# Query projection moved into the attention stage, output bias added once there, and VectorE/GpSimd work exchanged in the state-space stage

### What is the reference?

```python
x = x + cross_attention(layernorm(x), ctx)     # q = ln(x) @ wq.T + bq, 16 heads of 32; ends with out @ wo.T + bo
x = x + mamba_and_mlp(layernorm(x))            # dt = softplus(...); h = exp(dt*A)*h + dt*B*u; y = sum_n h*C
x = x + experts(layernorm(x))
```

### Which lines change?

`project_queries` is gone as a block. Its work opens `cross_attention`, in buffers that lie idle there at that time; x is loaded into two buffers, each batch of a group has a turn bank of its own, and the turn of group i + 1 stands between the second and the third product group of group i. The split of the key and value weights and of the first context block stands between the groups on VectorE. GpSimd adds the output bias to x after the layer norm has read it, and the sum is stored to DRAM (`x_scratch`); `mamba` reads that in place of x, and its own additions of the bias are gone.

In `mamba`, the rounded sum `(e + 1) - 1` of the softplus is made by GpSimd (after units 28 and 31) in place of VectorE (after units 25 and 27). In the front, VectorE makes the rounding error, the two sums of the first half of dt and the first dt*u, which GpSimd made. The front's two head projections write to two PSUM banks, and the first SiLU half waits for two of the four convolutions.

```diff
-def project_queries(nc, x, wq_t, bq, q_dram):
...
+        wq = v_sb[:, 2 * chunks:3 * chunks, :]
+        q_out = v_sb[:, 3 * chunks:4 * chunks, :].rearrange("p b (g t) -> p b g t", t=queries)
+        wq_hi, wq_lo = (k_lo[:, n, :].rearrange("p (k o) -> p k o", o=width) for n in range(2))
...
+        turned_ps, q_ps = scores[:, 0:group, :], scores[:, group:group + 2, :]
...
+            load_x(0)
+            sp.dma_start(wq, wq_t.rearrange("(k p) o -> p k o", p=P)).then_inc(wq_loaded, 16)
+            load_x(1)
...
+            load(0, 0)
+            for i in range(q_steps):
+                sp.wait_ge(bo_added, i + 1)
+                sp.dma_start(x_out_v[i], x_sb[i % 2]).then_inc(x_stored, 16)
+                if i + 2 < q_steps:
+                    sp.wait_ge(x_stored, (i + 1) * 16)
+                    load_x(i + 2)
+                store_queries(i)
+                if i == 0:
+                    sp.wait_ge(q_stored, 16)
+                    sp.dma_start(q_raw[:], q_dram[0]).then_inc(q_loaded, 16)
...
+            for i in range(q_steps):          # GpSimd
+                pool.wait_ge(moments_ready, i + 1)
+                pool.tensor_tensor(rstd[:], moments[:, :, 1], eps[:], ALU.add).then_inc(rstd_ready, 1)
...
+                pool.wait_ge(xn_ready, i + 1)
+                pool.tensor_tensor(x_sb[i % 2], x_sb[i % 2], bo_rows.unsqueeze(1).to_broadcast([P, group, width]),
+                                   ALU.add).then_inc(bo_added, 1)
...
+            normalise(0)                      # VectorE
+            dve.wait_ge(wq_loaded, 16)
+            dve.tensor_copy(wq_hi, wq).then_inc(wq_high, 1)
+            low_queries(0)
+            dve.wait_ge(wq_high, 1)
+            dve.tensor_tensor(wq_lo, wq, wq_hi.bitcast(F32), ALU.subtract).then_inc(wq_low, 1)
+            normalise(1)
+            low_queries(1)
+            split_weights(0, wk_loaded, wk_hi, wk_lo)
+            normalise(2)
+            low_queries(2)
+            split_weights(1, wv_loaded, wv_hi, wv_lo)
+            normalise(3)
             high_part(0, 0)
-            split_weights(0, wk_loaded, wk_hi, wk_lo)
-            split_weights(1, wv_loaded, wv_hi, wv_lo)
+            low_queries(3)
...
+            turn_queries(0)                   # TensorE
+            for i in range(q_steps):
+                project_queries(i, 0)
+                project_queries(i, 1)
+                if i + 1 < q_steps:
+                    turn_queries(i + 1)
+                project_queries(i, 2)
+                project_queries(i, 3)
...
             def rounding_error(j, h):         # mamba, GpSimd
+                pool.wait_ge(exp_ready, j * 2 + h + 1)
+                pool.tensor_tensor(pool_wait_taker[:], zeros[:, 0:1], zeros[:, 0:1], ALU.add)
+                pool.tensor_scalar(e_round[h], e_neg[h], 1.0, -1.0, ALU.add, ALU.add).then_inc(rounded, 1)
                 pool.wait_ge(rounded, j * 2 + h + 1)
                 pool.tensor_tensor(e_neg[h], e_neg[h], e_round[h], ALU.subtract).then_inc(low_ready, 1)
...
             def front(j, par):
-                add_bo(j)
                 norm_rstd(j)
...
-                rounding_error(j, 0)
-                make_dt(j, par, 0)
-                make_dt_u(j, par, 0)
-                rounding_error(j, 1)
...
-                    if not last and m == POOL_BO:
-                        add_bo(j)
...
             def silu_u(j, par):
-                act.wait_ge(x_taken, (j + 1) * pairs)
                 for h in range(2):
+                    act.wait_ge(x_taken, j * pairs + (h + 1) * (pairs // 2))
...
+            def first_dt(j, par):             # VectorE, in its front, after rounding_error(j, 0) and (j, 1)
+                dve.wait_ge(log_ready, j * 2 + 1)
+                dve.tensor_tensor(dt_half(par, 0), dt_half(par, 0), e_round[0], ALU.add).then_inc(log_added, 1)
+                dve.wait_ge(log_added, j * 2 + 1)
+                dve.tensor_tensor(dt_half(par, 0), dt_half(par, 0), e_neg[0], ALU.add).then_inc(dt_ready, 1)
+                dve.wait_ge(dt_ready, j * 2 + 1)
+                dve.wait_ge(u_ready, j + 1)
+                dve.tensor_tensor(dt_u[:, 0:2, :], dt[:, par, 0:2, :], u[:, par, 0:2, :], ALU.mult
+                                  ).then_inc(dt_u_ready, 1)
...
                     if m in DVE_CONV:
                         convolve(j, 1 - par, DVE_CONV.index(m))
-                    if m in DVE_M:
-                        round_sum(j, DVE_M.index(m))
...
-                ins = pe.matmul(work[:, 2, :], attn[:, b, g, :], wo[:, g, :], start=(g == 0),
+                ins = pe.matmul(work[:, 2 - b if first else 2, :], attn[:, b, g, :], wo[:, g, :], start=(g == 0),
                                     stop=(g == chunks - 1))
```

More of the change, by code:

```diff
@@ L39, in leave @@
         self.base, self.n = 0, before + per_iteration * iterations
-def project_queries(nc, x, wq_t, bq, q_dram):
[L47 to L201, removed]
-                pe.wait_ge(xn_lo_ready, (i + 1) * group + 2)
-                pe.wait_ge(weights_split, 2)
-                for g in range(chunks):
-                    if g >= 2:
-                        pe.wait_ge(q_ready, i * chunks + g - 1)
-                    cols = slice(g * P, (g + 1) * P)
-                    for n, (w, a) in enumerate(((wq_hi, xn_hi), (wq_lo, xn_hi), (wq_hi, xn_lo))):
-                        for k in range(chunks):
-                            ins = pe.matmul(q_ps[:, g % 2, :], w[:, k, cols], a[:, k, :],
-                                            start=(n == 0 and k == 0), stop=(n == 2 and k == chunks - 1))
-                    ins.then_inc(product_ready, 1)
-            run_steps(pe, body)
@@ L218, in cross_attention @@
-def cross_attention(nc, ctx_t, wk_t, wv_t, bk, bv, q_dram, attn_dram, heads):
+def cross_attention(nc, x, wq_t, bq, ctx_t, wk_t, wv_t, bk, bv, bo, q_dram, attn_dram, x_dram, heads):
     batches, width, keys = ctx_t.shape
@@ L238, in cross_attention @@
     PROJ, MAX = 1, 3
+    group = 4
+    q_steps = batches // group
+    T = group * queries
+    assert q_steps == 4 and x.shape == (batches, queries, width)
     with ExitStack() as ctx:
@@ L264, in cross_attention @@
         ones_f = sb("ones_f", [P, hd])
-        bk_sb, bv_sb = sb("bk_sb", [P, chunks]), sb("bv_sb", [P, chunks])
+        bk_sb, bv_sb, bq_sb = sb("bk_sb", [P, chunks]), sb("bv_sb", [P, chunks]), sb("bq_sb", [P, chunks])
+        eps, minus_half = sb("q_eps", [P, group]), sb("q_minus_half", [P, group])
+        wait_taker = sb("q_wait_taker", [P, 1])
+        stats, moments = sb("q_stats", [P, group, 6]), sb("q_moments", [P, group, 2])
+        rstd = sb("q_rstd", [P, group])
+        wq = v_sb[:, 2 * chunks:3 * chunks, :]
+        q_out = v_sb[:, 3 * chunks:4 * chunks, :].rearrange("p b (g t) -> p b g t", t=queries)
+        wq_hi, wq_lo = (k_lo[:, n, :].rearrange("p (k o) -> p k o", o=width) for n in range(2))
+        xn_hi = [k_hi[:, par, :].rearrange("p (k t) -> p k t", t=T) for par in range(2)]
+        xn_lo = [k_hi[:, 2 + par, :].rearrange("p (k t) -> p k t", t=T) for par in range(2)]
+        x_sb = [probs[:, 2 * par:2 * par + 2].rearrange("p n j d -> p (n j) d") for par in range(2)]
+        xn = prob_sums[:]
+        bo_rows = out_sb[:].rearrange("p g t -> p (g t)")
         scores = ctx.enter_context(nc.psum_tensor("scores", [P, BANKS, QW], F32))
         misc = scores[:, 0, :]
+        turned_ps, q_ps = scores[:, 0:group, :], scores[:, group:group + 2, :]
         proj = scores[:, PROJ:PROJ + 2, :]
@@ L288, in cross_attention @@
         attn_ready, attn_stored = sem("attn_ready"), sem("attn_stored")
+        wq_loaded, x_loaded = sem("q_weights_loaded"), [sem("q_x_even_loaded"), sem("q_x_odd_loaded")]
+        wq_high, wq_low = sem("q_weights_high"), sem("q_weights_low")
+        stats_ready, moments_ready, rstd_ready = sem("q_stats_ready"), sem("q_moments_ready"), sem("q_rstd_ready")
+        xn_ready, turned = sem("q_xn_ready"), sem("q_turned")
+        xn_hi_ready, xn_lo_ready = sem("q_xn_hi_ready"), sem("q_xn_lo_ready")
+        product_ready, q_ready = sem("q_product_ready"), sem("q_ready")
+        q_stored = sem("q_stored")
+        bo_loaded, bo_added, x_stored = sem("q_bo_loaded"), sem("q_bo_added"), sem("q_x_stored")
         block = ctx.enter_context(nc.Block())
         ctx_v = ctx_t.rearrange("b (k p) s -> b p k s", p=P)
+        x_v, x_out_v = (t.rearrange("(s b) t d -> s t b d", b=group) for t in (x, x_dram))
+        q_v = q_dram.rearrange("(s b) p g t -> s p b g t", b=group)
         def block_cols(s):
@@ L311, in load, with load_x, store_queries @@
                 sp.dma_start(c_raw[:], ctx_v[b, :, :, block_cols(s)]).then_inc(ctx_loaded, 16)
-            load(0, 0)
+            def load_x(i):
+                sp.dma_start(x_sb[i % 2], x_v[i]).then_inc(x_loaded[i % 2], 16)
+            def store_queries(i):
+                sp.wait_ge(q_ready, (i + 1) * chunks)
+                sp.dma_start(q_v[i], q_out).then_inc(q_stored, 16)
+            load_x(0)
```

(167 more changed lines are left out.)

### What did one profiled run look like?

One profiled execution on the slowest core, in us unless ns is written; L12 is line 12 of the kernel. 1 busy time (PEld: TensorE's weight loads), 2 busy tenths in 40 slices (PEclk: granted clock), 3 DMA queues, 4 the chain that ended last, 5 costly groups with the idle time before them and its releaser, 6 DMA issues. The chain is left out here.

```text
span 4181.1 us, 85247 instructions
## 1 busy us (share of the span) xinstructions
PE 3875.4 (93%) x34816; PEld 2803.6 (67%) x34816; DVE 2889.5 (69%) x3028; ACT 1712.3 (41%) x3437; POOL 1166.0 (28%) x546
## 2 busy tenths in 40 slices
PE   6899999999999999999999978888888888599998
PEld 4677777777777777777777755454445543288776
DVE  3576676667667666766776656999999999764433
ACT  2144234324423432442343235666666666322221
POOL 0110110111011011101111106766786678420000
PEclk8999999999999999999999988999999999899999
DMA  2110101011010101001010021110211011120000
GB/s 106 61 37 25 44 27 37 32 36 36 27 44 27 37 32 36 31 31 44 27 35 34 24 100 56 52 56 14 61 56 56 19 52 46 58 86 25 30 20 16
DMA packets 92165, 175.02 MB, mean 42 GB/s; under 512 B 7825, under 2 KB 12305, under 8 KB 91826
## 3 DMA queue, kind: packets, MB, share of 16 engines
q1 hardware_dynamic: 91826, 169.88, 12.5%
HBM read 148.63 MB, written 21.23 MB: 41 GB/s over the span
## 5 line engine op out<-in xcount | busy, mean ns | idle before, releaser
L353 POOL TENSOR_TENSOR c_lo<-c_raw,c_hi 128x2048 fp32r<-128x2048 f32 x64 | 294.6, 4604 | 1991.0 <-DVE c_hi L413 1991.0
L963 POOL TENSOR_TENSOR b_drive<-b_dt_u,b_bc 128x1024 f32<-128x1024 f32 x256 | 601.4, 2358 | 256.6 <-PE b_y L1371 256.3
L464 DVE TENSOR_TENSOR prob_sums<-prob_sums,probs 128x1024 f32<-128x1024 f32 x480 | 566.7, 1222 | 113.7 <-ACT probs L385 113.7
L1371 PE MATMUL b_y<-b_drive,b_ident 128*128 128x512 f32 x1024 | 504.8, 620 | 146.0 <-DVE b_drive L1236 145.8
L437 DVE TENSOR_REDUCE max_parts<-scores 128x2 f32<-128x1024 f32 x512 | 602.1, 1219 | 40.5 <-PE scores L561 40.5
L385 ACT ACTIVATE probs<-scores 128x512 f32<-128x512 f32 x1024 | 529.1, 604 | 213.6 <-PE scores L592 213.6
L1225 DVE TENSOR_TENSOR_SCAN b_decay<-b_decay,b_drive 128x1024 f32<-128x1024 f32 x256 | 585.8, 2288 | 29.8 <-POOL b_drive L963 21.5
L429 DVE SCALAR_TENSOR_TENSOR k_lo<-scores,bk_sb,k_hi 128x512 fp32r<-128x512 f32 x256 | 192.3, 751 | 552.8 <-ACT k_hi L370 552.8
L1371 PEld LDWEIGHTS b_y<-b_drive,b_ident 128*128 128x128 f32 x1024 | 187.2, 193 | 388.3 <-DVE b_drive L1236 232.0
L370 ACT ACTIVATE k_hi<-scores,bk_sb 128x512 fp32r<-128x512 f32 x256 | 176.3, 689 | 627.9 <-PE scores L513 627.9
L1103 ACT ACTIVATE b_decay<-b_dt,b_a 128x254 f32<-128x254 f32 x1024 | 425.0, 461 | 0.4
(11 more groups left out here) (217 smaller groups left out, 6306.8 us busy)
## 6 DMA issues: line engine op xcount, KB each, us to landing
c_raw<-in_ctx SPq DMA_DIRECT2D x64, 1024.0 KB, 5.0
b_bc<-bc_scratch SPq DMA_DIRECT2D x128, 256.0 KB, 4.3
q_x<-in_x SPq DMA_DIRECT2D x4, 1024.0 KB, 6.4
q_scratch<-q_out SPq DMA_DIRECT2D x4, 1024.0 KB, 4.6
q_raw<-q_scratch SPq DMA_DIRECT2D x16, 256.0 KB, 2.6
attn_scratch<-attn_out_sb SPq DMA_DIRECT2D x16, 256.0 KB, 2.0
b_attn<-attn_scratch SPq DMA_DIRECT2D x8, 512.0 KB, 6.2
b_x<-in_x SPq DMA_DIRECT2D x8, 512.0 KB, 7.3
```

What stands on the lines that cost most here:

```text
L353: pool.tensor_tensor(c_lo[:, slot], c_raw[:], c_hi[:, slot].bitcast(F32), ALU.subtract).then_inc(c_lo_ready, 1)
L464: dve.tensor_tensor(part, part, probs[:, u % 4], ALU.add).then_inc(summed, 1)
L963: pool.tensor_tensor(drive[:, m % 4], dt_u[:, 2 * p:2 * p + 2, :].unsqueeze(1).to_broadcast([P, SG, 2, T]), bc[:, g, 0].unsqueeze(2).to_br ...
L1371: ins = pe.matmul(y_ps[:], ident[:], drive[:, m % 4, s].rearrange("p c t -> p (c t)"), start=False, stop=(g == groups - 1 and s == SG - 1) ...
```

### How fast was the old version?

| what | value |
|---|---|
| time, median of 3 runs | 4182.89 us (4180.56 to 4186.31) |
| the profiled execution's own time | 4183.24 us |
| its span | 4181.1 us |
| mean granted TensorE clock in it | 0.981 |
| busy: PE / DVE / ACT / POOL | 3875.4 / 2889.5 / 1712.3 / 1166.0 us |
| GpSimd drive, 256 of 128x1024 | 601.4 us, 2358 ns each |
| VectorE scan, 256 of 128x1024 | 585.8 us, 2288 ns each; idle before them 29.8 us |
| VectorE product with C, 256 of 128x1024 | 313.1 us, 1223 ns each |

### Faster or slower?

Run time stayed within half a per cent, down by 0.43%.

| | before | after |
|---|---|---|
| time, median of 6 runs each | 4183.23 us (4175.92 to 4190.40) | 4165.18 us (4163.76 to 4166.66) |
| ratio of after to before | | 0.9957, 95% interval 0.9946 to 0.9968 |
| span of the profiled execution | 4181.1 us | 4162.3 us |

What follows compares the result with a forecast made beforehand. Three stretches bound otherwise: TensorE's wait before the first key product, GpSimd's chain in the front, GpSimd nearly without a pause in the steps. 4183 - 30 - 7 + 8 = 4154 us, range 4138 to 4170.

Steps and rivals of the forecast that it cites:

- dearest rounding: State-space steps: upper end assumed for one rounding on GpSimd, 2.35 us, the time of a two-input pass of 1024.
- smallest opening: Start of the kernel: least gain allowed for the opening, 22 us, if a third x group comes late.
- Opening: Up to the first key product: loads and weight splits go under the query products; near 83 us, about 30 us earlier.
- The feared late x group: Opening, query products: a third x group that comes late would leave a gain of 22 us.
- Front of the state-space stage: Before the first scan: VectorE's faster passes give 5 us, second head bank and SiLU halves about 2 more; 7 in sum.
- The second bank and the SiLU halves: Front of the state-space stage: second head projection bank and split SiLU give about 2 us more.
- Steps: Seven state-space steps: roundings of about 1.2 us on GpSimd delay a scan about 1.1 us a step; 8 us lost.
- the rival with 2.8 us: Steps: each GpSimd rounding costs 2.8 us, all 5.6 land on unit 3's scan, 39 us lost, 4185 us; slower 0.03.
- unit 3's scan: Each step, VectorE: this scan already waits 0.61 us for its drive and is delayed about 1.1 us more.

### Why the time is what it is, and where the prediction missed

The main cause of the small gain: the change removes about 49 us ahead of the first scan and loses 30.8 us in the steps behind it, nearly all by one of its parts, the rounded sum of the softplus moved to GpSimd. The sum takes 3.63 us there, twice in each of seven steps, in a stretch where GpSimd has no pause; VectorE's scans then waited 62.1 us for their drive, against 8.9 us before. With that part alone put into the kernel before, the time went from 4182.6 to 4213.8 us. With the sum put back on VectorE and all else kept, the changed kernel took 4139.0 us and its steps 26.8 us less; the other 4 us of the loss stay open.

- **Sign and range: right, the range by luck.** 4154 us were forecast, 4138 to 4170 as the range, and 4165.18 were measured. That hides two errors of opposite sign: with the opening and the front as forecast and the steps as measured it would have been 4183 - 30 - 7 + 31 = 4177 us. The range itself was too narrow for its own terms: its dearest rounding (2.35 us) and its smallest opening (22 us) together give 4176 us.
- **Opening, 30 us forecast: too small.** That loads and weight splits would go under the query products held: TensorE's 19.85 us wait before the first key product is gone. That product came 35.8 us earlier, at 77.15 and not 83 us. With that wait gone as a whole, the forecast left some 10 us for shorter stalls among the query products; it was 16 us (the last of them ended at 93.1 us, now near 77.2). About half of these are fewer stalls. The other half is that the same 256 turns and query products kept TensorE busy 56.8 us and not 65.2, while its granted clock over the opening rose from 0.86 to 0.96 of full speed. The feared late x group cost little: the last turn waited 2.81 us, and at most 1.39 us of it, VectorE's own wait for that x, was due to the load. Attention behind it was 5.9 us shorter, which was not forecast: 2.6 us in its first batch, where before the first products ran at a lower clock (the first four took 2.05 us, now 1.07; granted clock of the first 40 us 0.94, now 1.00); the remaining 3 us are spread over 15 batches and stay unexplained. With only the opening taken over and the state-space stage's bias additions dropped, the kernel took 4145.5 us, 37 us less than before.
- **Front of the state-space stage, 7 us forecast: the size was right.** It measured 7.1 us (78.4 to 71.3). VectorE took 1.23, 1.22 and 0.69 us for the two sums and dt*u, as forecast; the first scan then waited for ScalarE's decay. The second bank and the SiLU halves were not separated by a run. With the rounded sum on VectorE in both, the kernel with the new front took 4139.0 us and the one with the old front 4145.5 us, 6.4 us more. In the two profiled executions of these kernels, though, 8.4 us at the first scan (2507.5 and 2499.1) had shrunk to 0.3 us at the last (3574.0 and 3573.7); that of the old front was the fastest of its four, so how much of the front's gain lasts is open.
- **Steps, 8 us forecast as lost: the failed step.** The mechanism was right in the main: GpSimd is nearly without a pause from unit 28 to the next step's unit 3, and what VectorE no longer spent on the rounding went into waiting. The price of a rounding on GpSimd was not. The prediction estimated about 1.2 us for a rounding on GpSimd, between a memset of 512 elements (0.52 us) and a two-input pass of 1024 (2.35 us), and took the two-input pass as the upper end of its range; even the rival with 2.8 us was too cheap. It took 3.63 us. So the price is 7.7 us of GpSimd a step, with the two small waiting instructions, and not 2.4. Two smaller errors stand beside it. Two roundings of 1.2 us less 1.5 us of pauses are 0.9 us and not 1.1, so 6 us and not 8. And with 3.63 us that sum would give 40 us lost, not the 30.8 measured: it gives VectorE nothing at all for the 4.1 us a step that it no longer rounds, and it counts 1.5 us of GpSimd's pauses where one step of the kernel before had 2.0 us (0.63, 0.86 and 0.55). No run separates what each is worth.
- **Where it lands.** The prediction looked at unit 3's scan alone. In the step looked at the waits were on three scans: 1.98 us on unit 31, 4.93 on unit 0, 1.96 on unit 3. In the sum over the steps: 53.2 us more waiting for drives, about 7 more for ScalarE's decay, 28.7 less of rounding and some 4 less before the gate product on VectorE. That is 28 of the 30.8 us measured.
- **Length, not place.** With GpSimd rounding half the columns at the same place in its order (1.93 us) and VectorE the other half, waits for drives fell from 62.1 to 10.8 us and the kernel took 4149.1 us.

### What carries over to other kernels?

Before an operation moves to an engine with idle time (here GpSimd was 28% busy), look at the stretch where it would run. Here the work added to a stretch of the producer with almost no gaps came out at its consumer as waiting, nearly one for one: 7.7 us a step more on GpSimd, 7.6 us a step more waiting of VectorE's scans. The step grew by less, 4.4 us, above all because VectorE had 4.1 us less to do in it. Price the operation from a row of the same operation on that engine; where no row has it, a one-input pass need not be cheaper than a two-input one. A total inside the range is no proof of its terms: compare stage by stage.

### What did the runs show of the hardware?

**A two-step one-input pass on GpSimd is dearer than a two-input one.** `(e + 1) - 1` on 128x1024 fp32 took 3.63 us, a two-input sum or product of that size 2.36 us, and the same pass 0.69 us on VectorE in the front. It grows with the columns: 1.93 us for 512. All 14 of the changed kernel stood beside scans and products of VectorE and lay between 3.626 and 3.647 us; none was measured with VectorE idle. The Trainium skill (GPSIMD Engine Reference, Engine selection) calls one-input work on GpSimd roughly line-rate; for this form the measurement says otherwise.

**VectorE's rounding waits for GpSimd.** In the front, with GpSimd idle, it took 0.69 us; in the steps of the kernel before 2.45 and 1.65 us; and on half the columns still 2.18 and 2.50 us. In the run that shared the rounding, each of them ended 0.28 us after the GpSimd drive beside it:

```profile
2610.52 2.18 DVE L1161 TENSOR_SCALAR b_attn<-b_x 128x512 f32<-128x512 f32 x1
...
2619.55 2.50 DVE L1161 TENSOR_SCALAR b_spare<-b_mix 128x512 f32<-128x512 f32 x1
```

```profile
2610.06 2.36 POOL L942 TENSOR_TENSOR b_drive<-b_dt_u,b_bc 128x1024 f32<-128x1024 f32 x1 [2.35 <-PE b_y L1367]
...
2617.11 4.66 POOL L942 TENSOR_TENSOR b_drive<-b_dt_u,b_bc 128x1024 f32<-128x1024 f32 x2
```

2610.52 + 2.18 = 2612.70 and 2610.06 + 2.36 = 2612.42; 2619.55 + 2.50 = 2622.05 and 2617.11 + 4.66 = 2621.77. In the kernel before, with all the columns, the roundings (2.45 us from 2657.32, 1.65 us from 2666.61) ended at 2659.77 and 2668.26 us, 0.55 and 0.56 us after these two drives. All 14 roundings of either kernel show the same, 0.28 us for half the columns and 0.55 us for all, so only this part behind the drive goes with the columns:

```profile
2656.86 2.36 POOL L963 TENSOR_TENSOR b_drive<-b_dt_u,b_bc 128x1024 f32<-128x1024 f32 x1 [2.34 <-PE b_y L1371]
...
2665.35 2.35 POOL L963 TENSOR_TENSOR b_drive<-b_dt_u,b_bc 128x1024 f32<-128x1024 f32 x1 [0.86 <-PE b_y L1371]
```

The Trainium skill (SBUF — State Buffer, Who interferes with whom) says that VectorE in a two-port mode, which it lists for this kind of operation, and GpSimd hold the shared port pair for a whole instruction while the other blocks. These rows agree. So most of the 4.1 us that the rounding costs VectorE in a step is waiting, by the difference to 0.69 us each; a place beside a pause of GpSimd was not tried.
